# Steps of routing and tables issued one operation at a time, and the second layer's weights prepared after the last scatter

## The edit

There are three parts. First, each chain of small dependent VectorE operations in the routing (`nonzero`, `sigmoid`, `top1`, `top2`, `place`) and in the tables (`first_count`, `first_tables`, `first_done`, `count`, `jumps`, `last_tables`, `home`) is planned as single operations, each with a number of its own; the wait for the operation before stands ahead of an operation and no longer behind it. In `sigmoid` and `place` the order of some operations changes too. Second, the raw weights of the second layer are loaded (`load_wq`) after the last scatters of the last four blocks, into space that the scattered rows held, and summed and rounded (`weight_sums`, `ternary`) after that, before the first step of the second layer. Third, all numbers in `TIME` are new.

```diff
--- before.py
+++ after.py
@@ -54,252 +54,270 @@
...
-    "top1": [38.4892, 63.9348, 89.8240, 104.7234],
+    "top1": [
+        40.3049, 40.5849, 41.3252, 41.5922, 41.8592, 42.6972, 57.3353, 57.6153, 57.8823, 58.3560, 58.6230, 58.8900,
+        87.6137, 88.0874, 88.8277, 89.5680, 89.8480, 90.1280, 99.6264, 99.9064, 100.1734, 100.4404, 101.7073,
+        101.9743],
...
-    "sigmoid": [36.9532, 61.1982, 87.0874, 102.0605],
+    "sigmoid": [
+        38.4935, 39.2972, 39.5642, 39.8312, 55.6907, 56.2857, 56.5527, 56.8197, 85.1223, 85.9260, 86.3997, 87.1400,
+        97.7571, 98.3521, 98.6191, 98.8861],
...
-    "load_wq": [36.2889],
+    "load_wq": [139.2821],
...
-    "weight_sums": [47.0752],
+    "weight_sums": [144.5039],
-    "weight_total": [49.8613],
+    "weight_total": [146.9013],
-    "ternary": [51.8840],
+    "ternary": [147.7053],
...
@@ -400,8 +418,6 @@
 
         XFLAT = XIN[:, :, :, :].rearrange("p a b d -> p (a b d)")
         GATH = XFLAT[:, 2 * HID:4 * HID]
-        WUR = XFLAT[:, 0:2 * HID].rearrange("p (k n) -> p k n", k=2)
-        WDR = YS[:, :, :, :].rearrange("p a b d -> p (a b) d")
...
@@ -420,6 +436,8 @@
         HT = zf(0, 4 * RING * PITCH).rearrange("p (t d) -> p t d", d=PITCH)
+        WUR = zf(0, 1024).rearrange("p (k n) -> p k n", k=2)
+        WDR = zf(1024, 1024).rearrange("p (a d) -> p a d", a=4)
...
@@ -517,8 +535,15 @@
         for i in range(NE):
             at("sync", "load_expert", 0, lambda e, i=i: load_expert(e, i))
 
+        def scattered(e, b):
+            e.wait_ge(s_st[b % RING], 16 * 8 * (b // RING + 1))
+
+        def front_rows_gone(e):
+            for c in range(NBLK - RING, NBLK):
+                scattered(e, c)
+
         def load_wq(e):
-            e.wait_ge(S["xl"], 4)
+            front_rows_gone(e)
             e.dma_start(WUR, wuT.rearrange("(p b) n -> p b n", b=2)).then_inc(S["wq"], 16)
             for c in range(2):
...
@@ -929,12 +950,23 @@
             slot = 4 * (b0 % RING)
 
 
-            n = [18 * g]
-
-            def link(e, ins):
-                n[0] += 1
-                ins.then_inc(S["gch"], 1)
-                e.wait_ge(S["gch"], n[0])
+            done = [18 * g]
+
+            def chained(name, steps, fn):
+                ops = []
+
+                def step(e):
+                    if done[0]:
+                        e.wait_ge(S["gch"], done[0])
+                    if not ops:
+                        ops.append(fn(e))
+                        ins = next(ops[0])
+                    else:
+                        ins = ops[0].send(e)
+                    ins.then_inc(S["gch"], 1)
+                    done[0] += 1
+                for i in range(steps):
+                    at("vector", name, g, step, i)
 
...
             def nonzero(e):
                 e.wait_ge(S["glf"], b0 + blocks)
-                link(e, e.tensor_scalar(f(0), f(2), 0.0, 1e-30, ALU.is_equal, ALU.mult))
-                link(e, e.tensor_tensor(f(1), f(2), f(0), ALU.add))
-            at("vector", "nonzero", g, nonzero)
+                e = yield e.tensor_scalar(f(0), f(2), 0.0, 1e-30, ALU.is_equal, ALU.mult)
+                e = yield e.tensor_tensor(f(1), f(2), f(0), ALU.add)
+            chained("nonzero", 2, nonzero)
...
             def sigmoid(e):
-                link(e, e.reciprocal(f(4), f(1)))
+                e = yield e.reciprocal(f(4), f(1))
+                e = yield e.tensor_scalar(f(6), f(1), SAT, None, ALU.is_ge)
                 e.wait_ge(S["gsil"], g + 1)
-                link(e, e.tensor_tensor(f(5), f(2), f(4), ALU.mult))
-                link(e, e.tensor_scalar(f(6), f(1), SAT, None, ALU.is_ge))
-                link(e, e.scalar_tensor_tensor(out=f(3), in0=f(5), scalar=1.0, in1=f(6), op0=ALU.min, op1=ALU.max))
-            at("vector", "sigmoid", g, sigmoid)
+                e = yield e.tensor_tensor(f(5), f(2), f(4), ALU.mult)
+                e = yield e.scalar_tensor_tensor(out=f(3), in0=f(5), scalar=1.0, in1=f(6), op0=ALU.min, op1=ALU.max)
+            chained("sigmoid", 4, sigmoid)
...
-            def place(e):
-                k = [6 * g]
-
-                def link(ins):
-                    k[0] += 1
-                    ins.then_inc(S["pl"], 1)
-                    e.wait_ge(S["pl"], k[0])
+            w = GT * NE
+
+            def place_rows(e):
                 e.wait_ge(S["rank"], g + 1)
                 if g == 0:
                     e.wait_ge(S["bs"], 1)
-                w = GT * NE
-                link(e.tensor_tensor(r(0), LB[:, 0:w].rearrange("p (t e) -> p t e", e=NE),
-                                     filled.unsqueeze(1).broadcast_to([P, GT, NE]), ALU.add))
-                link(e.tensor_tensor(BASE[:, g + 1, :], LB[:, w:w + NE], filled, ALU.add))
-                for j, m in ((0, 6), (1, 10)):
-                    link(e.tensor_tensor(r(4 + j), r(0), r(m), ALU.mult))
-                    link(e.tensor_reduce(POSF[:, j, tiles], r(4 + j), AX.X, ALU.add))
+                else:
+                    e.wait_ge(S["pl"], 6 * g)
+                e.tensor_tensor(r(0), LB[:, 0:w].rearrange("p (t e) -> p t e", e=NE),
+                                filled.unsqueeze(1).broadcast_to([P, GT, NE]), ALU.add).then_inc(S["pl"], 1)
+
+            def place_base(e):
+                e.wait_ge(S["pl"], 6 * g + 1)
+                e.tensor_tensor(BASE[:, g + 1, :], LB[:, w:w + NE], filled, ALU.add).then_inc(S["pl"], 1)
+
+            def place_choice(e, j):
+                e.wait_ge(S["pl"], 6 * g + 2 + j)
+                e.tensor_tensor(r(4 + j), r(0), r(6 + 4 * j), ALU.mult).then_inc(S["pl"], 1)
+
+            def place_sum(e, j):
+                e.wait_ge(S["pl"], 6 * g + 4 + j)
+                e.tensor_reduce(POSF[:, j, tiles], r(4 + j), AX.X, ALU.add).then_inc(S["pl"], 1)
+
+            def place(e):
+                e.wait_ge(S["pl"], 6 * g + 6)
                 e.tensor_copy(POS[:, :, tiles], POSF[:, :, tiles]).then_inc(S["pos"], 1)
-            at("vector", "place", g, place)
+            at("vector", "place", g, place_rows, 0)
+            at("vector", "place", g, place_base, 1)
+            at("vector", "place", g, lambda e: place_choice(e, 0), 2)
+            at("vector", "place", g, lambda e: place_choice(e, 1), 3)
+            at("vector", "place", g, lambda e: place_sum(e, 0), 4)
+            at("vector", "place", g, lambda e: place_sum(e, 1), 5)
+            at("vector", "place", g, place, 6)
...
-        def link(e, ins):
-            links[0] += 1
-            ins.then_inc(S["pt"], 1)
-            e.wait_ge(S["pt"], links[0])
+        def table_steps(name, key, steps, fn):
+            ops = []
+
+            def step(e):
+                if links[0]:
+                    e.wait_ge(S["pt"], links[0])
+                if not ops:
+                    ops.append(fn(e))
+                    ins = next(ops[0])
+                else:
+                    ins = ops[0].send(e)
+                if ins is not None:
+                    ins.then_inc(S["pt"], 1)
+                    links[0] += 1
+            for i in range(steps):
+                at("vector", name, key, step, i)
 
         def whole(e, out, rows, bias):
-            link(e, e.tensor_scalar(SM[:, 4, :], rows, bias, 1.0 / P, ALU.add, ALU.mult))
-            link(e, e.tensor_scalar(SM[:, 5, :], SM[:, 4, :], MAGIC, None, ALU.add))
-            link(e, e.tensor_scalar(out, SM[:, 5, :], MAGIC, float(P), ALU.subtract, ALU.mult))
+            e = yield e.tensor_scalar(SM[:, 4, :], rows, bias, 1.0 / P, ALU.add, ALU.mult)
+            e = yield e.tensor_scalar(SM[:, 5, :], SM[:, 4, :], MAGIC, None, ALU.add)
+            e = yield e.tensor_scalar(out, SM[:, 5, :], MAGIC, float(P), ALU.subtract, ALU.mult)
+            return e
...
+        def tiles_of(r):
+            p = [q for q in range(NPH) if FIRST_PAIR[q] <= r][-1]
+            return min(2, TILES[p] - 2 * (r - FIRST_PAIR[p]))
+
         def homes(r):
             i = r - FIRST_PAIR[1]
             if i < 0:
@@ -1205,7 +1275,6 @@
                     if p == NPH - 1:
                         e.wait_ge(S["zr"], 16 * NE)
                 if r == 0:
-                    e.wait_ge(S["wt"], 6)
...
-            arrived = 16 * sum(1 if q + 1 in FIRST_PAIR else 2 for q in range(r % NX, r + 1, NX))
+            arrived = 16 * sum(tiles_of(q) for q in range(r % NX, r + 1, NX))
...
             def y_out(e):
                 e.wait_ge(S["acc"], s + 1)
-                if r == 0:
-                    e.wait_ge(S["wt"], 6)
...
             def front_rows_done(e):
-                for c in range(NBLK - RING, NBLK):
-                    scattered(e, c)
+                front_rows_gone(e)
+                e.wait_ge(S["wt"], 6)
+
```

More of the change, by code:

```diff
@@ L56 @@
 TIME = {
[L57 to L63, removed]
-    "top1": [38.4892, 63.9348, 89.8240, 104.7234],
-    "sigmoid": [36.9532, 61.1982, 87.0874, 102.0605],
-    "load_expert": [4.3201, 4.8001, 5.2801, 5.7601, 6.2401, 18.9427, 19.9027, 21.0377],
-    "load_wq": [36.2889],
+    "home": [
```

(132 more changed lines are left out.)

129 lines of the change are left out of this document (64 added, 65 removed), and 228 rows, old and new, of the table TIME.

## The program it belongs to

```python
def moe(x, gate_w, w1, w2, w3, ws1, ws2, ws3):           # rows xf: 4096 x 256
    top_scores, sel_idx = top_k(sigmoid(xf @ gate_w.T), 2)
    for k in range(2):
        xs = xf * top_scores[:, k][:, None]
        h = silu(einsum('td,ehd->teh', xs, w1)) * einsum('td,ehd->teh', xs, w3)
        routed += einsum('teh,te,edh->td', h, one_hot(sel_idx[:, k], 8), w2)
    return silu(xf @ ws1.T) * (xf @ ws3.T) @ ws2.T + routed

def weight_quant(w):
    scale = clip(mean(abs(w)), EPS, None)
    return clip(round(w / scale), -1.0, 1.0) * scale

x = x + moe(x @ W.T + (x @ A[i].T @ B[i].T) * s[i], ...)
v = einsum('bct,bcd->bdt', x, weights[conditions])
x = x + bitlinear(square(relu(bitlinear(v, w_up))), w_down)   # fwht, 8 bit rows, weight_quant
```

## The kernel as it stood

| What | Value |
|---|---|
| median of 3 runs | 364.23 us (361.19 to 365.89) |
| time of the profiled execution, its span | 362.54 us, 360.7 us |
| TensorE busy over the span | 327.6 us (91%) |
| VectorE busy | 274.7 us (76%) |
| ScalarE busy | 228.4 us (63%) |
| GpSimd busy | 170.5 us (47%) |
| 50 to 60 us: TensorE, VectorE busy | 9.98, 9.67 us |
| 90 to 100 us: TensorE, VectorE busy, granted clock | 7.90, 8.22 us, 0.66 |
| 110 to 120 us: TensorE, VectorE busy | 8.63, 9.21 us |
| 130 to 140 us: TensorE, VectorE busy | 8.24, 9.56 us |
| 150 to 160 us: TensorE, VectorE busy | 8.21, 3.18 us |
| first long gap of VectorE in the second phase | 4.23 us, until 156.54 us |
| load of the second layer's weights, median from issue to landing | 8.3 us (512 KB) and 8.5 us (two of 256 KB) |

### One profiled run, no edit

One profiled execution on the slowest core, in us unless ns is written; L12 is line 12 of the kernel. 1 busy time (PEld: TensorE's weight loads), 2 busy tenths in 40 slices (PEclk: granted clock), 3 DMA queues, 4 the chain that ended last, 5 costly groups with the idle time before them and its releaser, 6 DMA issues.

```text
span 360.7 us, 8698 instructions
## 1 busy us (share of the span) xinstructions
PE 327.6 (91%) x2564; PEld 304.5 (84%) x2564; DVE 274.7 (76%) x724; ACT 228.4 (63%) x534; POOL 170.5 (47%) x147
## 2 busy tenths in 40 slices
PE   8889999998888988989999969998799998899994
PEld 8789999997677978979998969987787897787883
DVE  2377899898879998436665537896759989999964
ACT  3376343333245447657776749889658869988943
POOL 1010047557627777200000688788678888871000
PEclk9999999999699999999999999999899999999998
DMA  6987664412357686575688897668757556652113
GB/s 195 368 305 276 204 254 161 152 46 107 105 146 217 214 264 215 164 210 167 197 250 245 212 249 128 103 127 165 138 104 135 73 74 111 127 98 49 35 55 118
DMA packets 53948, 59.17 MB, mean 164 GB/s; under 512 B 9872, under 2 KB 47888, under 8 KB 53904
## 3 DMA queue, kind: packets, MB, share of 16 engines
q1 hardware_dynamic: 40896, 40.94, 36.3%
q0 software_dynamic: 12432, 17.57, 24.1%
q10 hardware_dynamic: 576, 0.10, 0.2%
HBM read 33.00 MB, written 25.59 MB: 162 GB/s over the span
## 4 chain that ended last, share of the span: by engine, by line
PE 43%; DVE 15%; DMA 13%; ACT 9%; issue 8%; SPq 6%; POOL 5%; ACTq 1%; DVEq 0%; POOLq 0%
PE UP L1289 7%; POOL hs L1037 4%; DMA XR<-in_xT 3%; DMA X<-ys,POSY 3%; PE DN L1343 3%; DMA YS<-in_wdT 2%; PE UP L866 2%; PE TR L1256 2%; PE AUX L1454 2%; DVE XSL L1274 2%; DMA ys<-YS 2%; PE AUX L1664 2%; SPq L733 2%; PE UP L1503 2%; DMA XIN<-hs 1%
## 5 line engine op out<-in xcount | busy, mean ns | idle before, releaser
L1389 POOL DMA_INDIRECT X<-ys,POSY x64 | 102.4, 1599 | 78.4 <-DMA ys<-YS 53.0
L1037 POOL DMA_INDIRECT hs<-ZF,POS x64 | 64.9, 1014 | 57.5 <-DVE POS L1029 39.0
L1289 PE MATMUL UP<-WH,XSH 128*128 x142 | 42.6, 300 | 0.9 <-DVE T L1310 0.5
L1289 PE MATMUL UP<-WH,XSL 128*128 x142 | 39.9, 281 | 0.0
L1289 PE MATMUL UP<-WL,XSH 128*128 x142 | 39.9, 281 | 0.0
L1310 DVE SCALAR_TENSOR_TENSOR T<-UP,SCOL,T 128x128 f32<-128x128 f32 x71 | 21.6, 345 | 15.1 <-ACT T L1303 14.2
L1303 ACT ACTIVATE T<-UP,SCOL 128x128 f32<-128x128 f32 x71 | 22.3, 366 | 13.7 <-PE UP L1289 12.0
L1274 DVE TENSOR_TENSOR XSL<-TR,XSH 128x512 fp32r<-128x512 f32 (+1 forms) x36 | 24.4, 679 | 5.8 <-ACT XSH L1269 5.3
L1289 PEld LDWEIGHTS UP<-WH,XSH 128*128 128x128 f32 x142 | 26.7, 188 | 1.6 <-issue 1.4
L1354 ACT ACTIVATE YS<-DN 128x512 f32<-128x512 f32 (+1 forms) x36 | 21.3, 592 | 9.5 <-DMA ys<-YS 5.4
L807 PE MATMUL AUX<-WH,ZR 128*128 128x264 f32 x128 | 25.9, 297 | 1.3 <-ACT ZF L830 1.3
(11 more groups left out here) (281 smaller groups left out, 998.2 us busy)
## 6 DMA issues: line engine op xcount, KB each, us to landing
ys<-YS SPq DMA_DIRECT2D x42, 256.0 KB, 2.7
XIN<-hs SPq DMA_DIRECT2D x71, 132.0 KB, 2.4
X<-in_x SPq DMA_DIRECT2D x8, 512.0 KB, 8.7
out<-X SPq DMA_DIRECT2D x16, 256.0 KB, 2.8
X<-in_WE SPq DMA_DIRECT2D x8, 384.0 KB, 8.3
ZF<-in_xT SPq DMA_DIRECT2D x4, 512.0 KB, 5.2
XR<-in_xT SPq DMA_DIRECT2D x4, 512.0 KB, 6.8
hs<-ZERO SPq DMA_DIRECT2D x8, 132.0 KB
```

The source lines that it names most:

```text
L1037: e.indirect_dma_start(hs, bass.IndirectOffsetOnAxis(ap=POS[:, k, t0 + t:t0 + t + 1], axis=0), HT[:, slot + t, :], None).then_inc(s_st[b % ...
L1289: mm = e.matmul(UP[s % 2][:, c * 256:c * 256 + 256], v[:, r % 2, k, c * P:(c + 1) * P], w[:, cols], start=(n == 0), stop=(n == 5))
L1389: e.indirect_dma_start(X1[:, tt, :], None, ys[p], bass.IndirectOffsetOnAxis(ap=POSY[:, k, tt:tt + 1], axis=0), compute_op=ALU.add).then_in ...
```

## Expected

The prediction took VectorE, nearly full from 40 to 140 us and delaying GpSimd's scatters, to bound the front. It summed 364.2 - 6 (earlier last scatter) + 2 (weights' work in the second phase) to about 360 us, range 354 to 367.

## On the chip

New time over old: 1.0073, so slower.

The changed kernel takes 364.62 us (median of 36 runs) and the kernel before 362.24 us (median of 36). The ratio is 1.0073, with a 95% interval of 1.005 to 1.0096: the change makes the kernel slower by 0.7%, 2.6 us, where 360 us with a gain of 4 us was forecast.

The account below looks back on a forecast made before the run.

Parts of the forecast that it names:

- The front's gain: Routing and shared-expert stretch, about 40 to 150 us: last scatter 5 to 8 us sooner, 6 taken because TensorE is nearly full.
- the 7.5 us of weights' work: VectorE in the front: two sums of 1.2 us, six passes of 0.7 to 0.8 us and small steps, moved to second phase.
- what delays VectorE ahead of the third group's scatters: Before 105.93 us, VectorE delays were claimed to delay the last scatter one for one, as 32 scatters then run almost back to back.
- The estimate for the chains: Split VectorE chains: about 0.1 us at each of about 50 places, 5 us, perhaps 3 of them before 105.93 us.
- the last scatter starts the second phase: Phase boundary near 146.65 us: the end of GpSimd's last scatter was claimed to release the second phase's tiles.
- The price at the start of the second phase: Weights' work, 7.5 us behind a load of 5 to 8 us, mostly hidden by idle time at 150 to 160; 2 us lost.
- the sum itself: Whole kernel: 364.2 us less 6 for the earlier last scatter plus 2 at the second phase's start, about 360 us.
- Its starting point: Time of the kernel before, taken as 364.2 us, from which the forecast subtracted 6 and added 2.
- The way to the other side: Second phase's start: late weights stall VectorE, 12 us less an existing stall of 5, against a gain of only 3: about 368 us.

## Review

### Why the prediction was wrong

**The main cause of the slowdown is a reordering of the tail, and within it the order of GpSimd's last 32 gathers.** The forecast was 360 us and the changed kernel took 364.62 us, against 362.24 us for the kernel before. All issue orders are new in the change, also in the second layer, which the rest of the change does not touch. In the new order the second gather of row tile 27 is the 28th of the last 32 instead of the 24th. Four gathers are 7.4 us (4 times 1.55 + 0.30). TensorE, which issues in a fixed order, reaches the matmuls that need it at about 314.6 us, stands for 3.26 us until the gather has landed, and then works at half clock until some time between 322 and 324 us. With nothing but these 32 gathers in their old order the changed kernel took 360.77 us against 361.56 us for the kernel before, ratio 0.9959; the change as it is has 1.0073. The difference of 1.1% is 4.1 us. With the whole tail in the old order the ratio was 0.994. With the new tail alone, put on the kernel before, it was 1.0231.

**The front's gain was forecast in kind, but too small.** The forecast was that the last scatter comes 5 to 8 us sooner, 6 in the middle; it comes 8.9 us sooner (136.79 against 145.69), outside that range. With the second layer's weights prepared in the front again the last scatter starts at 141.47 us, so 4.2 us come from the split chains and their new places, where 3 were counted ahead of the third group's scatters, and 4.7 us from the 7.5 us of weights' work that has left the stretch. That what delays VectorE ahead of the third group's scatters delays the last one as much holds: these start 8.5 us sooner. The estimate for the chains, 0.1 us at each of some 50 places, 5 us of VectorE, compares with 6.0 us less busy time.

**That the last scatter starts the second phase was wrong for the changed kernel.** The prediction carried the scatters' lead over to the second phase whole. But the first tile load of that phase was issued at 148.69 us, only 1.3 us sooner than before (150.01), and with the weights early again, where the last scatter starts 4.7 us later, at 148.27 us. SyncE has the load behind the output store of an earlier tile pair.

**The price at the start of the second phase was put at 2 us; it was 5 to 6 us.** The first tile pairs' outputs there come 2.8 to 3.6 us sooner than before, from a lead in the scatters of 8.9 us, so some 5 to 6 us are lost there. The prediction looked for the price in the weights: 7.5 us of work on VectorE behind a load of 5 to 8 us. The load landed 3.7 to 4.1 us after its issue. Against the kernel with the weights early the changed kernel's outputs come 2.2 to 2.3 us later, so the late weights do cost about the 2 us forecast in this stretch. The work on VectorE is the smaller part of that: with these operations laid singly behind ten tile pairs the outputs came only 0.4 to 0.6 us sooner. The larger part is the clock: in the changed kernel the 18 expert matmuls from 155.66 us on take 3.74 us, at a granted clock of 0.56 to 0.58, and with the weights early 2.45 us, at 1.00. Why the clock stays up there is open, since the waits ahead are nearly the same. In time neither the kernel with these operations laid singly (ratio 1.0035, interval 0.9991 to 1.0079) nor that with the weights early (1.0029, 0.9986 to 1.0071) can be told from the change (1.005 to 1.0096). What is lost beyond this is the lead that the first tile load never had. The chain of waits of the changed kernel, start and duration of its longer pieces:

```profile
146.27 0.60 ACT YS L1421
...
147.56 0.96 SPq L1285
...
149.23 2.69 DMA XIN<-hs
...
151.95 1.35 ACTq L1300
...
154.10 0.60 ACT XSH L1338
...
154.72 0.70 DVE XSL L1343
...
155.66 2.46 PE UP L1358 x12
```

From the output of an earlier pair, behind whose store SyncE issues the first tile load, to the first expert matmuls it takes 9.4 us (146.27 to 155.66): reading the tile table, the load, reading the expert numbers, and two evictions. The last scatter had started 9.5 us before this chain. In the kernel before TensorE still had work of the first phase and of the shared expert in this time (18.21 of 20 us busy from 150 to 170 us, 13.96 in the changed kernel); in the changed kernel more of that work has been done earlier, 55 rows of it by 150 us. That this is why the chain shows is argued from the traces, and no run isolates it. TensorE stands for 2.7 us in three waits between 151 and 156 us, and the clock falls to 0.56 behind them, so that the 12 matmuls take 2.46 us where 1.4 us is usual. That the load sits behind the store is a part of it: with the first two tile loads moved ahead of two stores the first load was issued at 145.35 us, the time from the ninth pair's output to the first of the second phase fell by 2.5 us (23.68 against 26.16 us), and the clock stayed full. The gain in time was not settled (ten runs from 357.98 to 365.32 us, median 363.31 against 363.00). How the rest of the first loss divides among the pieces of this chain stays open.

**The step that failed was the sum itself.** It took the lead at the last scatter (6 us), subtracted what is lost at the phase's start (2 us), and carried the difference to the end as if the remaining 200 us were unchanged. The change renews the issue order of every engine to the end of the kernel; the prediction put that part at nothing without a reason, and it cost about 4.1 us by the order of 32 gathers alone. At the end of the second phase 2.3 of its 4 us were left (the last pair's output starts at 258.03 us, before at 260.31). Its starting point, 364.2 us from three runs, was also 2 us above the 362.24 us of 36 runs. The way to the other side that it named, weights that land late and stop VectorE, does not occur: the sums start at 155.86 us without a wait for them. The slowdown came by a way that it did not name. With the tail's order undone the kernel has a ratio of 0.994 (0.9895 to 0.9985), which is a gain of 2.2 us (0.6% of 363.00) against the 4 forecast. That the lead at the start of the second phase, 2.8 to 3.6 us, came near the 4 us forecast is luck: the front gave 3 us more than the sum had it and the start of the phase cost 3 to 4 us more.

### What to carry to other kernels

Where every engine issues in a fixed order, a gain in one stage is only kept if the orders of the later stages fit the new times; price a regenerated order as a change of its own, and look in each later stage for the instruction that needs the latest gather or load, at what place the producer's queue has it, and when the consumer arrives. A release has several conditions, and the one that came last before the change need not be the last after it: here the scatters came 8.9 us sooner and the load behind them 1.3 us, because a store stood ahead of it in SyncE's order. Faster work ahead of a phase boundary can also use up the work that hid the boundary's latency, so follow the chain load, table read, first matmul and ask what runs meanwhile. A stall of TensorE costs more than its length when the clock falls behind it: 2.8 us more of waiting made 5.0 us here. And a count of instructions in a fixed stretch misleads when the kernels enter it at different points; compare the times of the same output.

### What the hardware showed that was not expected

A wait of 3.26 us of TensorE was followed by some 5 us of work at half clock: the granted clock was 0.67 between 316 and 318 us, 0.50 until 322 us and 1.00 again from 324 us; over 312 to 324 us the changed kernel did 40 rows, and 85 with the gathers reordered. The length of a wait alone did not tell whether the clock falls. A wait of 3.08 us in the kernel before (until 213.34 us) left it at 1.00, while one of 3.41 us at the same work in the changed kernel (until 209.67 us) was followed by 0.72 and 0.50 in the stretches of 2 us from 210 and 212 us. Three short waits of 0.83, 1.00 and 0.83 us between 151 and 156 us in the changed kernel were followed by 0.56 and 0.58, and three of 0.87, 1.01 and 0.86 us at the same place with the weights early left it at 1.00.

A gather of 128 rows of 1 KB by GpSimd landed 3.8 us after issue (median of 32, 3.7 to 4.1). The Trainium skill, DMA: Bandwidth & Descriptors, section Anatomy of one DMA, gives a fit for DMAs issued by GpSimd of a fixed 2.0 us and 436 bytes per ns, by which 131,072 bytes would take an estimated 2.3 us; the measurement decides, and these gathers, which also add to their target, take longer.

On VectorE, putting foreign operations inside chains of dependent small ones took 6.0 us off its busy time at the same work: it was 268.3 to 269.1 us in the traces of all six kernels with split chains and 274.7 us in both without. In the timeline a dependent operation starts 0.02 to 0.03 us after the end of the last one, an independent one some 0.08 us ahead of it.
